# Keys and values of the first cross attention computed inside the Mamba loop

### Which function is being tuned?

```python
# Mamba, for each direction (256 channels, 16 states)
step: h = exp(dt * A) * h + (dt * u) * B;  y = sum_n(h * C)
x = layernorm(x + out_proj((y + D * u) * silu(z)))
# first cross attention (B = 8, L = 100, S = 1444, 16 heads of 8)
Q = x @ Wq + bq;  K = ctx @ Wk + bk;  V = ctx @ Wv + bv
P = softmax(Q K^T / sqrt(8))
x = layernorm(x + (P V) @ Wo + bo)
# then: Fourier layer, grouped attention, second cross attention, expert layer
```

### What was edited?

The keys and values of all 8 sequences are made inside the Mamba loop, one sequence in seven units from unit 8 on, in the two spare PSUM banks. Each third of K is multiplied once; ScalarE evicts a bf16 part, TensorE subtracts this part in PSUM by a product with the negated identity, and ScalarE evicts the next, three times. V is evicted by ScalarE without its bias, whose product with Wo is added to the output bias instead. K's parts and V go to HBM for all sequences, issued by ScalarE, which also issues the context's loads; the attention loads them back. ScalarE's side work in a unit now stands one unit later, behind the decays. The buffers of the product with C are three instead of two. In the attention the scores use four PSUM banks instead of three, the product with V is issued for a whole tile at once and has 17 instead of 32 columns per group, the first blocked queries are made by VectorE, and the remaining parts of Q by GpSimd. The load of the late weights moves from the Mamba loop to the start of the attention.

```diff
-        PAD, BRING = NC - 1, 4
+        PAD, BRING, GRING = NC - 1, 4, 3
...
+        _, k16 = carve(0)
+        KPARTS = [k16(3 * S).rearrange("p (i n) -> p i n", i=3) for _ in range(2)]
...
-        G = [f32(T) for _ in range(2)]
+        G = [f32(T) for _ in range(GRING)]
...
+        NEGI = b16(128)
+        VSTAGE = f32(KT * 8 * 17)
+        VST = VSTAGE.rearrange("p (t g n) -> p t g n", t=KT, g=8)
+        KH = [b16(S) for _ in range(2)]
...
-        LATER = (((1, 0), 5, 11), ((1, 1), 18, 24), ((0, 1), 34, 40))
+        LATER = (((1, 0), 4, 10), ((1, 1), 21, 27), ((0, 1), 35, 41))
+        HOIST0, HOIST = 8, 7
+        K_TURN = {(0, 0): (0, 0), (1, 0): (0, 1), (2, 0): (0, 2), (3, 0): (1, 0), (4, 0): (1, 1), (5, 0): (1, 2), (1, 1): (2, 0), (2, 1): (2, 1), (3, 1): (2, 2)}
+        V_TURN = {(6, 0): 0, (4, 1): 1, (5, 1): 2}
...
+            def contexts(s):
+                b, r = hoist_turn(s)
+                for bank in range(2):
+                    if (r, bank) in K_TURN:
+                        c, step = K_TURN[r, bank]
+                        at, n = KC[c]
+                        if step == 0:
+                            use(bank)
+                            nc.tensor.wait_ge(ctx_ld[b % 2], 16 * (b // 2 + 1))
+                            nc.tensor.wait_ge(ld["l0x"], 16)
+                            m = nc.tensor.matmul(PS[:, SPARE_BANK + bank, 0:n], wts["l0_wk"], CT[b % 2][:, at:at + n], start=True, stop=True)
+                        else:
+                            nc.tensor.wait_ge(pool_prep, POOL_MADE["negi"])
+                            nc.tensor.wait_ge(hk_ev, k_count(b, bank, r - 1, step - 1))
+                            m = nc.tensor.matmul(PS[:, SPARE_BANK + bank, 0:n], NEGI, KPARTS[b % 2][:, step - 1, at:at + n], start=False, stop=True, skip_group_check=True)
+                        m.then_inc(hk_mm, 1)
+                    if (r, bank) in V_TURN:
+                        c = V_TURN[r, bank]
+                        use(bank)
+                        nc.tensor.wait_ge(ctx_ld[b % 2], 16 * (b // 2 + 1))
+                        for i in range(4):
+                            n = rows(4 * c + i)
+                            at = (4 * c + i) * 128
+                            m = nc.tensor.matmul(PS[0:n, SPARE_BANK + bank, i * 128:i * 128 + 128], CT[b % 2][:, at:at + n], wts["l0_wv"], start=(i == 0), stop=True, skip_group_check=True)
+                        m.then_inc(hv_mm, 1)
...
+            def act_transfers(s):
+                if s == 4:
+                    nc.scalar.dma_start(packs["l0x"], a["pack_l0x"]).then_inc(ld["l0x"], 16)
+                    load_ctx(nc.scalar, 0, 0)
+                if s == 7:
+                    load_ctx(nc.scalar, 1, 1)
+                b, r = hoist_turn(s - 1)
+                if r == HOIST - 1:
+                    store_k(b)
+                    if b + 2 < B:
+                        nc.scalar.wait_ge(hv_mm, 3 * b + 3)
+                        load_ctx(nc.scalar, b + 2, b % 2)
+                if r == 0 and b >= 1:
+                    store_v(b - 1)
...
+            def contexts(s, bank):
+                b, r = hoist_turn(s - 1)
+                if (r, bank) in K_TURN:
+                    c, step = K_TURN[r, bank]
+                    at, n = KC[c]
+                    nc.scalar.wait_ge(hk_mm, k_count(b, bank, r, step))
+                    if b >= 2 and step == 0:
+                        nc.scalar.wait_ge(kp_st, 16 * (b - 1))
+                    i = nc.scalar.activation(KPARTS[b % 2][:, step, at:at + n], PS[:, SPARE_BANK + bank, 0:n], ACT.Identity, bias=wts["l0_bk"][:, 0:1])
+                    i.then_inc(hk_ev, 1)
+                    if step == 2:
+                        nc.scalar.wait_ge(hk_ev, k_count(b, bank, r, step))
+                        nc.scalar.sem_inc(spare_free[bank], 1)
+                if (r, bank) in V_TURN:
+                    c = V_TURN[r, bank]
+                    nc.scalar.wait_ge(hv_mm, v_count(b, bank, r))
+                    if b >= 1:
+                        nc.scalar.wait_ge(v_st, 16 * b)
+                    if b == 0:
+                        nc.scalar.wait_ge(pool_prep, POOL_MADE["va_one1"])
+                    full = 4 if c < 2 else 3
+                    i = nc.scalar.activation(VST[:, 4 * c:4 * c + full, :, 0:16], PS[:, SPARE_BANK + bank, 0:full * 128].rearrange("p (t g n) -> p t g n", t=full, g=8), ACT.Copy)
+                    if full < 4:
+                        i = nc.scalar.activation(VST[0:KLAST, KT - 1, :, 0:16], PS[0:KLAST, SPARE_BANK + bank, 384:512].rearrange("p (g n) -> p g n", g=8), ACT.Copy)
+                    i.then_inc(hv_ev, 1)
+                    nc.scalar.wait_ge(hv_ev, v_count(b, bank, r))
+                    nc.scalar.sem_inc(spare_free[bank], 1)
...
-                spare_users(s)
+                for j in range(2):
+                    contexts(s, j)
+                side_users(s)
+                act_transfers(s)
+            for j in range(2):
+                contexts(UNITS1, j)
+            store_k(B - 1)
+            store_v(B - 1)
...
+        def store_k(b):
+            nc.scalar.wait_ge(hk_ev, 9 * b + 9)
+            nc.scalar.dma_start(a["k_parts"][b].rearrange("i p n -> p i n"), KPARTS[b % 2]).then_inc(kp_st, 16)
+        def store_v(b):
+            nc.scalar.wait_ge(hv_ev, 3 * b + 3)
+            nc.scalar.dma_start(a["v_rows"][b], VSTAGE).then_inc(v_st, 16)
+        def load_kh(b, u):
+            nc.sync.dma_start(KH[u], a["k_parts"][bass.ds(b, 1), 0].rearrange("b p n -> (b p) n")).then_inc(kh_ld[u], 16)
...
-                if s >= 2:
-                    nc.vector.wait_ge(y_added, s - 1)
-                nc.vector.tensor_tensor(two(G[s % 2]), two(H[s % 2]), PS[:, C_BANK:C_BANK + 2, 0:HT], ALU.mult).then_inc(g_ready, 1)
+                if s >= GRING:
+                    nc.vector.wait_ge(y_added, s - GRING + 1)
+                nc.vector.tensor_tensor(two(G[s % GRING]), two(H[s % 2]), PS[:, C_BANK:C_BANK + 2, 0:HT], ALU.mult).then_inc(g_ready, 1)
...
+        MAX_KT, M_AT = 10, 10
+        QK_BANKS, JOB_BANK = (0, 1, 2, 6), 7
...
-            pe_mt(0, *turn(3))
-            for c in range(3):
-                pe_v(c, 0, *turn(4 + c))
-            nc.tensor.wait_ge(ctx_ld[1], 16)
-            for c in range(3):
-                pe_k(c, 1, *turn(7 + c))
+            pe_mt(0, 0)
...
-                nc.tensor.wait_ge(exp_done, b * UNITS + (4 * kt + 2 * r + 2 + 3))
+                nc.tensor.wait_ge(exp_done, b * UNITS + (4 * kt + 2 * r + 2 + 4))
                 for j in range(4):
                     p = 4 * r + j
-                    m = nc.tensor.matmul(PS[32 * j:32 * j + 32, 5, 2 * L * r:2 * L * (r + 1)], VA[u][:, kt, p, :], PT[kt % 2][:, p * 2 * L:(p + 1) * 2 * L],
+                    m = nc.tensor.matmul(PS[32 * j:32 * j + 17, 5, 2 * L * r:2 * L * (r + 1)], VA[u][:, kt, p, :], PT[kt % 2][:, p * 2 * L:(p + 1) * 2 * L],
...
-                        if kt > 0 and g % 2 == 1:
-                            pv(b, u, kt - 1, g // 2)
-                    if more and kt in V_AT:
-                        pe_v(V_AT.index(kt), 1 - u, *job(f"V{V_AT.index(kt)}", b, more))
-                    if more == 2 and kt in K_AT[0:2]:
-                        if kt == K_AT[0]:
-                            nc.tensor.wait_ge(ctx_ld[u], ctx_count(b, u) + 16)
-                        pe_k(K_AT.index(kt), u, *job(f"K{K_AT.index(kt)}", b, more))
+                        if kt > 0 and g == 1:
+                            for r in range(2):
+                                pv(b, u, kt - 1, r)
                     if more and kt == M_AT:
-                        pe_mt(b + 1, *job("M", b, more))
+                        pe_mt(b + 1, b * 2 + 1)
...
-            nc.vector.wait_ge(q_cut, 2)
-            nc.vector.tensor_tensor(QR, Q32, QP[0], ALU.subtract).then_inc(q_cut, 1)
-            nc.vector.wait_ge(q_cut, 3)
-            nc.vector.tensor_copy(QP[1], QR).then_inc(q_cut, 1)
-            nc.vector.wait_ge(q_cut, 4)
-            nc.vector.tensor_tensor(QP[2], QR, QP[1], ALU.subtract).then_inc(q_cut, 1)
+            block_queries(nc.vector, 0, 0)
...
-            nc.vector.wait_ge(va_init, 8)
-            for c in range(3):
-                dve_vev(c, 0, 0, turn(4 + c)[0])
...
-        def sp_keys(kb, u, after=()):
-            again = [(kst_ld[u], loads_until(kb, u, 96) - 96)] if not isinstance(kb, int) or kb > 1 else []
-            waits(nc.sync, *after, (k_cut, kb * 9 + 9), *again)
-            nc.sync.dma_start(a["k_parts"][u].rearrange("i p n -> p i n"), KPARTS[:, u:u + 3, :]).then_inc(kp_st, 16)
-            nc.sync.wait_ge(kp_st, kb * 16 + 16)
+        def sp_keys(b, u):
             for t, (_, pk) in enumerate(TERMS):
                 nc.sync.dma_start(KST[u][16 * t:16 * t + 16, :, :],
-                                  a["k_parts"][u, (pk - u) % 3].rearrange("(p i) n -> i p n", i=16)).then_inc(kst_ld[u], 16)
```

(65 more changed lines are left out.)

223 lines of the change are left out of this document (98 added, 125 removed).

### Where does the old version spend its time?

How to read it: one execution, slowest core, us unless ns; L and a number is a source line. 1 busy time by engine, 2 the same in 40 slices (tenths; PEclk the granted TensorE clock), 3 DMA queues, 4 the chain that set the end, 5 groups by cost and what they waited for, 6 DMA issues and landing times.

```text
span 1125.2 us, 17911 instructions
## 1 busy us (share of the span) xinstructions
PE 951.3 (85%) x5466; PEld 545.4 (48%) x5502; DVE 725.3 (64%) x1115; ACT 566.8 (50%) x1109; POOL 491.2 (44%) x336
## 2 busy tenths in 40 slices
PE   6676676675899799799998698899999999999776
PEld 3332332331444444444444444477677777766344
DVE  3689989969667467467640554476786687673252
ACT  3445444443476466566675567345345434443244
POOL 2596766625433224224100112056777576757001
PEclk9799999996899899899999999689999999999998
DMA  2364534306479448457450300110011000000010
GB/s 63 112 227 165 206 128 146 103 1 122 96 85 151 106 49 146 97 63 136 87 54 1 101 19 15 53 54 27 27 53 50 29 26 26 27 1 0 1 32 27
DMA packets 47941, 81.88 MB, mean 73 GB/s; under 512 B 13553, under 2 KB 27345, under 8 KB 47746
## 3 DMA queue, kind: packets, MB, share of 16 engines
q1 hardware_dynamic: 46722, 75.48, 29.8%
q10 hardware_dynamic: 1152, 5.50, 1.6%
HBM read 68.43 MB, written 10.00 MB: 70 GB/s over the span
## 4 chain that ended last, share of the span: by engine, by line
PE 57%; ACT 7%; DVE 7%; issue 6%; POOL 2%; ACTq 0%; another core or an unknown queue 0%; POOLq 0%; DVEq 0%
PE ps L1402 10%; PE ps L1425 9%; PE ps L741 8%; PE ps L759 7%; PE ps L706 4%; PE ps L1369 4%; DVE arena L926 3%; PE ps L682 2%; PE ps L795 2%; PE ps L1134 2%; PE ps L675 2%; ACT arena L1236 2%; PE ps L1382 1%; POOL arena L1514 1%; PE ps L1443 1%
## 5 line engine op out<-in xcount | busy, mean ns | idle before, releaser
L1514 POOL TENSOR_TENSOR arena<-arena 128x800 f32<-128x800 f32 x96 | 185.0, 1927 | 113.1 <-ACT arena L1486 112.3
L827 ACT ACTIVATE arena<-ps 128x400 f32<-128x400 f32 (+1 forms) x384 | 172.4, 504 | 81.0 <-PE ps L759 78.4
L905 DVE TENSOR_REDUCE arena<-ps 128x1 f32<-128x512 f32 (+3 forms) x273 | 168.0, 653 | 55.5 <-PE ps L706 26.8
L1486 ACT ACTIVATE arena<-arena 128x400 f32<-128x400 f32 x192 | 101.0, 536 | 133.6 <-DVE arena L1544 133.3
L1544 DVE TENSOR_TENSOR arena<-ps,arena 128x400 f32<-128x400 f32 x192 | 106.4, 568 | 88.4 <-PE ps L1425 88.3
L1402 PE MATMUL ps<-arena 128*128 128x400 f32 (+1 forms) x384 | 150.6, 501 | 0.3 <-issue 0.3
L453 POOL TENSOR_TENSOR arena<-arena 128x800 f32<-128x800 f32 x63 | 118.8, 1891 | 50.6 <-DVE arena L552 44.2
L759 PE MATMUL ps<-arena 97*128 97x200 bf16 (+1 forms) x768 | 124.4, 254 | 18.4 <-issue 12.9
L552 DVE TENSOR_TENSOR_SCAN arena<-ps,arena 128x400 f32<-128x400 f32 x128 | 119.6, 977 | 20.5 <-ACT ps L382 10.3
L706 PE MATMUL ps<-arena 128*128 128x512 bf16 (+3 forms) x276 | 107.4, 398 | 16.7 <-DVE arena L926 13.6
L382 ACT ACTIVATE ps<-arena 128x396 f32<-128x396 f32 x128 | 75.2, 594 | 89.9 <-DVE arena L552 84.0
(11 more groups left out here) (206 smaller groups left out, 1405.6 us busy)
## 6 DMA issues: line engine op xcount, KB each, us to landing
arena<-b_rows SPq DMA_DIRECT2D x64, 400.0 KB, 3.5
arena<-k_parts SPq DMA_DIRECT2D x48, 361.0 KB, 13.2
k_parts<-arena SPq DMA_DIRECT2D x8, 1083.0 KB, 5.3
ctxT<-ctx_t SPq DMA_DIRECT2D x10, 722.0 KB, 4.1
arena<-ctx SPq DMA_DIRECT2D x8, 704.0 KB
ctxT<-ctx_t ACTq DMA_DIRECT2D x6, 722.0 KB, 4.8
weights_late<-pack_late SPq DMA_DIRECT2D x1, 1737.5 KB, 8.5
arena<-arena SPq DMA_DIRECT2D x16, 100.0 KB
```

The costliest lines, as they stand in the source:

```text
L827: nc.scalar.activation(PT[kt % 2][0:n, g * HT:(g + 1) * HT], PS[0:n, unit % 3, 0:HT], ACT.Exp).then_inc(exp_done, 1)
L905: nc.vector.tensor_reduce(MX[0:m, t, c:c + 1], PS[0:m, 3 + unit % 2, 0:KC[c][1]], X_AXIS, ALU.max).then_inc(mx_read, 1)
L1514: nc.gpsimd.tensor_tensor(DS[0:n, :], PT5[kt % 2][0:n, :], (ZERO if kt == 0 else DS)[0:n, :], ALU.add).then_inc(ds5, 1)
```

### How long did it take before?

| what | value |
|---|---|
| time, median of 3 | 1132.33 us |
| profiled execution | 1127.0 us, span 1125.2 us |
| TensorE (PE) busy | 951.3 us (85%) |
| VectorE (DVE) busy | 725.3 us (64%) |
| ScalarE (ACT) busy | 566.8 us (50%) |
| GpSimd (POOL) busy | 491.2 us (44%) |
| moved by DMA | 81.88 MB, mean 73 GB/s |

### What was expected?

TensorE was taken to bound the loop over sequences, VectorE the Mamba loop. 1132 - 40 (loop) - 8 (ahead of it) + 8 (Mamba) = 1092 us; some 4 us less by four score banks gave 1088 us, range 1066 to 1114.

### Faster or slower?

The kernel now needs 4.3% less time.

The median went from 1132.99 us (1129.38 to 1135.04, four runs) to 1082.94 us (1079.63 to 1089.08, four runs). The ratio is 0.957, with a 95% interval from 0.952 to 0.962. The profiled executions span 1125.2 and 1082.3 us.

The account below looks back on a forecast made before the run.

Parts of the forecast that it names:

- The step that failed: Loop over sequences: products of V and K, 24.7 and 19.3 us busy, lie nearly all on TensorE's path; 40 us gained.
- this limit: Loop over sequences: VectorE's maxima, 164.4 us, become the next limit but leave the room for the gain.
- Ahead of the loop: Before the loop over sequences: V products, a wait and some of VectorE's cutting of Q go; 8 us gained.
- a wait of 3.11 us: Ahead of the loop over sequences: a wait on a transfer, which goes because V and stacked keys come from HBM early.
- The Mamba loop: Mamba loop, bounded by VectorE, pays for the added work: 8 us longer in all.
- 15 us of price: Mamba loop: 10 us lost as TensorE becomes as long as VectorE or slightly longer, 5 us by transfers holding up ScalarE.
- 7 us of gain: Mamba loop: VectorE idle 12 of 60 us between 40 and 100 us; side work behind the decays gives back some 7 us.
- 66 us of products: Mamba loop: K, V and subtractions add 66 us to TensorE over 56 units, 1.2 us a unit, against about 1.0 free.
- the subtractions: Mamba loop: 48 bf16 subtractions on TensorE take some 10 us, estimated below the half record of K.
- The 5 us for ScalarE waiting for V's store: Mamba loop: about 21 MB of added transfers may hold up ScalarE where it waits for V's store, 5 us.
- Four score banks: Attention scores: four banks remove small waits of TensorE, some 4 us gained.
- The strongest way to the other side: Mamba loop: products, evictions and transfers lengthen each of 56 units by 1 us or more, ending near 1140 us; slower: 0.05.

### Why the prediction held, and which of its terms were wrong

The forecast was 1088 us in a range of 1066 to 1114, and 1082.94 us was measured, down from 1132.99 us. The sum came out near the measurement, but not by the way that was forecast.

**The main cause.** The first cross attention's loop over sequences became 38.7 us shorter (313.0 to 274.3 us in the traces). Two things made this. First, TensorE no longer makes V and K in it, and ScalarE and VectorE no longer evict them: a full turn fell from 39.4 to 35.5 us, and with the products and their evictions put back into the kernel after, turns without a stop took 38.9 to 39.3 us. Second, the body of TensorE's loop lies elsewhere in its program and is not loaded anew at the loop's two returns (it runs two sequences a pass and three passes): with its old work and only the loop's code shifted in the program, the kernel before ran the two turns with a return in 39.6 us each instead of 47.6 and 46.9, 15.4 us less. The whole time of that run fell by 3 us only, as its added instructions delayed the start by 5 us and two other turns were 4.7 us longer. In whole times, the products alone put back made 18.6 us of the 50 (1101.5 us against 1082.9), and products with their evictions 32.7 us (1115.6 us).

**The step that failed.** The prediction said that the products of V and K, 44 us busy with no idle time before them, lie nearly all on the path, and took 40 us for them. They were worth 18.6 us in the run that put back nothing else, and 14.1 us in seven of the loop's eight turns. A row with no idle time before it tells that the engine came to it without waiting, not that the engine waits less once it is gone. As soon as the products left, TensorE met the next limit: the row maxima of VectorE, four a tile at 0.653 us, stand in the chain of after, and a tile takes 2.9 us with them; with a product in it, it takes 3.3 us. The prediction named this limit and said that it leaves room. In the ten of twelve tiles that have maxima, these fill 2.6 of the 2.9 us.

**What filled the gap.** Two terms were missing. The evictions, 0.66 us twice for a third of K, held up the exponentials and through them TensorE by nearly 2 us at a time in the trace of before. With them put back as well, the kernel took 14.1 us more than with the products alone, and the seven turns 17.1 us more, of which 6.9 us are two stops that no semaphore explains and about 10 us the evictions. And before, TensorE stopped for 6.0 us at each of the loop's two returns, where its body was loaded anew; with the lower granted clock around the stops (0.93 against 1.00) this cost 15.4 us. In the seven turns products, evictions and returns are then 14, 10 and 15 us, beside the 36.2 us by which these turns became shorter. That their sum is as large as the 40 us taken for the products alone is luck.

**Ahead of the loop**, from Mamba's output projection to the first scores, 8 us were forecast, and 9.6 us came in this pair of traces; no run tested them alone. 4.4 us are between the transpose of the maxima and the first scores (7.8 to 3.5 us), where 4.24 us of V products and then the products of K of the next sequence stood, and the rest is in the preparation of the queries and the maxima. The prediction took a wait of 3.11 us in this place for one on a transfer. It was VectorE waiting for TensorE, which stood behind those products of K; it went for that reason.

**The Mamba loop.** The prediction had it 8 us longer, as 15 us of price less 7 us of gain. It was 1.3 us shorter in this pair of traces, and 1.0 us longer if the average of four traces with the same Mamba part is taken (237.3 against 236.3 us). The gain was of the right size: with the side work and the third buffer alone in the kernel before, the loop ended 7.7 us earlier. The price was too large: with six of eight sequences left out of the loop after, it ended some 7 us earlier than the average of the four traces (230.0 against 237.3 us), which makes about 10 us for all. That 66 us of products would nearly fill TensorE's idle time was right in sum, 66.6 us, and TensorE rose from 32.7 to 47.3 of 50 us; but the subtractions were put at 10 us and took 16.3, and K and V, put at 26 and 30, took 23.7 and 26.6. The 5 us for ScalarE waiting for V's store were 1.3 us. It was GpSimd that waited for transfers, 16.5 us for B's rows instead of 3.2, mostly off the path.

**Four score banks** were given 4 us of gain. They gave none: with three banks and the product with V in halves the kernel took 1079.3 us against 1082.9. The middle turns of the loop took 33.5 us instead of 35.5, so that banks and grouping together cost 2.0 us a turn.

**The strongest way to the other side**, each unit of the Mamba loop longer by 1 us or more, did not happen. The price was about 10 us over 56 units, 0.17 us a unit.

### What carries over to other kernels?

Before all of an engine's busy time is booked as gain, find the engine that is next in line in the same stretch and work out its time for one turn; what is taken off the first pays only down to there. Count the readers of a product with it, because an eviction in the engine that frees the other banks can hold the path as long as the product. And where one engine stands still at the return of a loop with no releaser, compare the number of instruction packets between two kernels and where the loop's body lies in the program: a shift by instructions ahead of the loop can take the stop away. Read a gain inside a loop turn by turn: the sum over all turns hid one of 2.0 us a turn behind one stop and one turn at a lower granted clock.

### What did the runs show of the hardware?

TensorE's loop body was kept over its return when it touched seven packets of 256 instructions, and loaded anew when it touched eight. With the same body of 1654 instructions, the start at instruction 1221 (eight packets) gave 44 packets, 17 of them in the second and third pass, and a stop of 6.0 us in two pieces at each return. The start at 1341 (seven) gave 27 packets, none between 375 and 542 us, and no stop at the returns. Six other kernels fit: a body of eight packets was fetched again (44 packets), and five bodies of seven were not (26 to 29).

The Trainium skill, in "Runtime: NRT & Kernel Launch", section "Instruction fetch mechanics", states that TensorE's instruction memory is 128 KiB, 2048 instructions, refilled in blocks of 16 KiB, and that a taken branch whose target is not in the current window of two pages forces a fetch before execution can go on. The packets of 16 KB and the stops at the returns of the kernel before agree with it. That a body of seven blocks is kept agrees with the size of 2048 instructions. The same section also says that the memory is only two lines of 16 KiB; for TensorE the traces here contradict that, as the kernel after fetched no packet between 354 and 518 us, over two returns of a body of seven blocks.

TensorE's granted clock was 0.93 from 372 to 420 us, where it stood still for 6.0 us in two pieces, and 1.00 in the same turn without the stops (380 to 420 us in the shifted kernel).

120 instructions that only wait on semaphores long met delayed TensorE's first product by 5.2 us, from 8.57 to 13.81 us, though it waits there for a load.
